# Small moves in the order of work of a fused attention and state-space kernel: constants, weights, one DMA, warm-up matmuls

## Chip, cores, metric

One core of one Trainium2 chip. The metric is the device time of one execution in microseconds (us); lower is better.

## The reference, cut to what matters

```python
x = x + two_attention_blocks(gn(x))      # windows of 7x7 ("b"), then a grid of 8x8 ("g")
x = x + s4d(gn(x))                       # x: (1, 32, 56, 56) float32

def tblock(x, ...):                      # run once as "b", once as "g", 4 heads of 8
    net = mha(x) + x                     # softmax(q k^T * 8**0.5 + bias) v, then a projection
    net = layernorm(net)
    return fc2(fc1(net)) + net

def s4d(x):                              # 32 channels, 3136 tokens, width 256
    h = x @ W_enc + b_enc
    K = 2 * Re(sum(C * Bd * exp(dtA * t)))      # 16 taps of each of 256 channels
    y = gelu(causal_conv(h, K) + D * h)
    g = y @ W_glu + b_glu
    h = layernorm(h + g[:256] * sigmoid(g[256:]))
    return h @ W_dec + b_dec
```

gn is a normalization of each of the 32 channels over the image.

## The kernel before, in words

Every engine has a program of its own, written out by hand; semaphores tie them together. Nothing is planned by a tool, so the order of the code is the order of work on each engine. The image has 3136 pixels. It is worked on in four stages.

1. **Head.** SyncE (SP) and ScalarE (ACT) issue the loads of the image in quarters (xq), of `sel` (a 128x128 table of picks) and of the image in windows (x1). VectorE (DVE) takes the statistics of the quarters (`group_norm_by_quarters`, from L1078), TensorE (PE) adds the four quarters of a channel with one matmul whose weights are `repeat32` (L1792), DVE makes mean and variance of it, ACT the factor `gr` (L824 to L829). `repeat32` is a sum of two parts of `sel` (L1199). `pick_sums` and `pick_tables` (L1199 to L1212) make other small tables of `sel`; `key_rows` (L1182 to L1193) makes `ones` without it. `keep_running(n)` (L1765) is n matmuls of zeros, which keep PE busy. The first weights, par_b, are loaded by GpSimd's (POOL's) queue at L475.
2. **Block "b"**: five groups of windows. In each, for group g, PE makes `turned_scores`, `values`, `project(g-1)`, `scores(g+1)`, `variance(g-1)`, `attend` in two halves, and `feed_forward` of the rows of group g-1. ACT makes the exponentials, DVE the row maxima (L1225) and the normalizations (L1266), POOL splits the normalized rows into two halves of 16 bits (`norm_halves`, L704 and L706), for which `feed_forward` waits (s_ynl).
3. **Block "g"**: the same with four groups (g = 0 to 3). Between its `norm_halves`, POOL makes the 16 taps of the state-space layer: `tap_powers(levels)`, four levels, each doubling the taps; `tap_weights` (products `gt`, L648, semaphore s_gt); `enc_weights` (L656, L658). PE turns `gt` around in `tap_weights` (8 transposes, L1772) in the last group, g = 3, between `variance` and `attend`; ACT copies the result (`tap_copy`, L953). At the end of "g" DVE adds each row to the image, turns it to image order and takes its statistics (L1277, L1285, L1302).
4. **S4D tail**: convolution (L1882), then for each of 7 chunks n (last = 6) the gated layer (L1917), its residual on DVE (L1512, L1519, `gated_residual(n, a)`), `residual_lo`, statistics of tokens, `token_scale(n-2)` (L1498: zt, waits for POOL's L779), `decoded_back(n-2)` on PE (L1968: turns zt back) and `output(n-2)`. For n = 6, `token_scale(4)` stands after `gated_residual(6, 1)`, and `decoded_back(4)` behind `decode(5)` and `mean_square_of_sum(5)`.

POOL's order around the change in block "g" is this:

```python
            first_tap()
            pool.dma_start(wglu[:, :, :], w_glu).then_inc(s_wg, 16)
            tap_powers((0, 1))
            norm_halves("g", 0)
            tap_powers((2, 3))
            tap_weights()
            norm_halves("g", 1)
            enc_weights()
            dec_weights()
```

Of the kernel before, what the change touches and what calls it, by code (L numbers as in the profile page):

```python
# [16 lines left out]
ALU = mybir.AluOpType  # L17
# [45 lines left out]
def vit_s4d_kernel(nc, x, x_win, consts, pick, stage_b, stage_g, s4d, w_glu, tab_b, tab_g, out):  # L63
    with ExitStack() as ctx:
# [401 lines left out]
        def _(pool):  # L466
# [7 lines left out]

            pool.dma_start(par["b"][0:96, 0:288], stage_b[0:96, 0:288]).then_inc(s_pb, 16)  # L475
            nc.gpsimd.memset(eps[:, :], 1e-5).then_inc(s_eps, 1)
# [176 lines left out]

            def enc_weights():

                nc.gpsimd.tensor_copy(wencst[:, :], s4("wenc", 96)).then_inc(s_we, 1)  # L656
                pool.wait_ge(s_we, 1)
                nc.gpsimd.tensor_tensor(wencst[64:96, :], p1[64:96, S4D_AT["wenc"][0]:S4D_AT["wenc"][0] + 256],  # L658
                                        wencst[64:96, :], ALU.subtract).then_inc(s_we, 1)

                pool.wait_ge(s_we, 2)
# [71 lines left out]
            pool.dma_start(wglu[:, :, :], w_glu).then_inc(s_wg, 16)  # L733
            tap_powers((0, 1))
            norm_halves("g", 0)
            tap_powers((2, 3))
            tap_weights()
            norm_halves("g", 1)
            enc_weights()
            dec_weights()  # L740
# [58 lines left out]
        def _(act):  # L799
            for q in range(2, 4):  # L800
                act.dma_start(xq[32 * q:32 * q + 32, :],
                              x_win[:, q * (PX // 4):(q + 1) * (PX // 4)]).then_inc(s_xq, 16)

            def image_piece(piece):
# [263 lines left out]
            last = NCH - 1  # L1068
# [8 lines left out]
        def _(dve):  # L1077
            def group_norm_by_quarters():  # L1078

                dve.wait_ge(s_xq, 64)  # L1080
                for i in range(2):
# [6 lines left out]
                                               in1=mean_q[:, 1:2], op0=ALU.mult, op1=ALU.add).then_inc(s_gn, 1)  # L1088
                pick_sums()
                dve.wait_ge(s_gnm, 1)  # L1090
# [90 lines left out]

            def key_rows():  # L1182

                nc.vector.memset(key_of[:, :, :], 0.0).then_inc(s_keyz, 1)
                dve.wait_ge(s_keyz, 1)
                for i, k in enumerate("bg"):
                    for w in range(2):
                        ins = nc.vector.memset(key_of[64 * w:64 * w + geometry(k)[1], i, w:w + 1], 1.0)
                ins.then_inc(s_key, 1)
                dve.wait_ge(s_key, 1)  # L1190
                for i in range(2):
                    ins = nc.vector.tensor_copy(ones[:, i, :].rearrange("p (r w d) -> p r w d", r=2, w=2),
                                                key_of[:, i, :].unsqueeze(1).unsqueeze(3).broadcast_to([128, 2, 2, 8]))  # L1193
                ins.then_inc(s_const, 1)

            def pick_sums():

                dve.wait_ge(s_sel, 16)
                nc.vector.tensor_tensor(repeat32[:, :], sel[:, 0:96], sel[:, 32:128], ALU.add).then_inc(s_const, 1)  # L1199
                residue = sel[:, 0:64]  # L1200
                nc.vector.tensor_reduce(head_of[:, :], residue.rearrange("p (a h j) -> p h a j", a=2, h=4), AX.XY,
                                        ALU.add)
                nc.vector.tensor_reduce(col_of[:, :], residue.rearrange("p (b j) -> p j b", j=8), AX.X, ALU.add)
                nc.vector.tensor_reduce(half_of[:, :], residue.rearrange("p (a l) -> p a l", a=2), AX.X,
                                        ALU.add).then_inc(s_const, 1)

            def pick_tables():

                dve.wait_ge(s_const, 3)
                nc.vector.tensor_scalar(negsel[:, :, :], head_of[:, :].unsqueeze(2).broadcast_to([128, HEADS, 64]),  # L1210
                                        -8.0, None, ALU.mult)
                nc.vector.scalar_tensor_tensor(out=mask[:, :].rearrange("p (j a) -> p j a", a=2),  # L1212
                                               in0=col_of[:, :].unsqueeze(2).broadcast_to([128, 8, 2]), scalar=0.125,
                                               in1=half_of[:, :].unsqueeze(1).broadcast_to([128, 8, 2]),
                                               op0=ALU.mult, op1=ALU.mult).then_inc(s_const, 1)

# [11 lines left out]
            def spread_max(k, g):  # L1228

                dve.wait_ge(s_mx[k], 2 * g + 2)  # L1230
                dve.wait_ge(s_const, 4)
                nc.vector.transpose(mxt[:, g % 2, :], mx[:, g % 2, :]).then_inc(s_mxt[k], 1)
# [122 lines left out]
            nc.vector.memset(fill[:, :], 0.0).then_inc(s_fill, 1)  # L1355
            key_rows()
            group_norm_by_quarters()
            for k in "bg":
                n = geometry(k)[2]
                if k == "b":  # L1360
                    window_f32(0)
                    window_lo(0)
                    spread_projection("b")
                    pick_tables()
                    dve.wait_ge(s_cst, 32)
# [163 lines left out]
            for n in range(NCH):  # L1529
                gated_residual(n, 0)  # L1530
                if 2 <= n < last:
                    token_scale(n - 2)
                gated_residual(n, 1)
                if n == last:
                    token_scale(n - 2)
                residual_lo(n)
# [13 lines left out]
        def _(pe):  # L1550
# [93 lines left out]
            def turned_scores(k, g, hp):  # L1644
# [15 lines left out]
                for j in range(nw):  # L1660
                    for i in range(2):
                        for w2, (r, j0, nj) in enumerate(strips[k][g]):
                            if j >= nj:
# [7 lines left out]
                                             start=False, stop=True, skip_group_check=True)  # L1671
                pe.wait_ge(s_const, 4)
                pe.wait_ge(s_mxe[k], g + 1)
# [114 lines left out]
            pe.wait_ge(s_fill, 1)  # L1788
            keep_running(9)
            pe.wait_ge(s_const, 2)  # L1790
            pe.wait_ge(s_gn, 3)
            nc.tensor.matmul(ps[0:96, 2, 0:2], repeat32[:, :], mean_q[:, :], start=True, stop=True).then_inc(s_gnm, 1)  # L1792
            keep_running(4)
            pe.wait_ge(s_gnr, 3)
            keep_running(5)
            pe.wait_ge(s_uhi["b"], 1)
            keep_running(3)
            for k in "bg":
# [19 lines left out]
                for g in range(groups[k]):  # L1818
# [12 lines left out]
                    if g < last:  # L1831
                        scores(k, g + 1, 1)
                    if g == last:
                        if k == "b":
                            fold_constant("g")
                        else:
                            pe.wait_ge(s_mx[k], 2 * groups[k])
                            tap_weights()
                    attend(k, g, 0)
                    for i in (8 + 4 * g, 9 + 4 * g):  # L1840
                        if i < 2 * n:
                            qk(k, i)
                    if k == "b" and g == last - 1:
                        pe.wait_ge(s_mx[k], 2 * groups[k])
                        fold("g")
                    keep_running(1)
# [146 lines left out]
            for n in range(NCH):  # L1993
# [7 lines left out]
                if 1 <= n < last:  # L2001
                    mean_square_of_sum(n - 1)
                if 2 <= n < last:
                    decoded_back(n - 2)
            decode(last - 1)
            mean_square_of_sum(last - 1)
            decoded_back(last - 2)
            decode(last)
# [92 lines left out]
```

## Time and profile before

| | |
|---|---|
| time, median of 3 runs | 222.04 us (221.85 to 224.07) |
| time of the profiled execution | 222.04 us |
| its span, from the first to the last instruction | 220.2 us |
| PE busy | 196.3 us (89%) |
| DVE, ACT, POOL busy | 151.0, 128.7, 102.7 us |
| chain that ended last, by engine | PE 63%, DVE 15%, ACT 8%, issue 6%, POOL 4%, DMA 2% |

The span starts with the first instruction of any engine; 1.84 us of the execution lie around it. The chain is followed back from the last instruction to what released each one. Times of rows are counted from the start of the span. A matmul's busy time has a part in which the next one already runs.

### The profile page before, as it was taken

The page shows a single profiled execution, that of the slowest core. Times are in us where ns is not written, and L with a number is a line of the kernel's source. Part 1 is how long each engine was busy: PE and PEld are TensorE (multiplying, and loading weights), DVE is VectorE, ACT ScalarE, POOL GpSimd, SP SyncE. Part 2 cuts the span into 40 slices and gives each one's busy share as a digit, 9 for nine tenths or more (in the row PEclk, how much of TensorE's full clock was granted, in tenths as well). Part 3 has the DMA queues.
Part 4 walks back from the last instruction along what each step waited for, and adds up shares of the span by engine and source line. Part 5 has one row for each costly group of instructions (what it writes and reads, how often), then busy time and mean ns, then how long its engine had stood idle before and what let it go on. Part 6 is the DMA issues. An engine that isn't in the chain of part 4 may idle for free.

```text
span 220.2 us, 6316 instructions
## 1 busy us (share of the span) xinstructions
PE 196.3 (89%) x2539; PEld 101.3 (46%) x2539; DVE 151.0 (69%) x300; ACT 128.7 (58%) x248; POOL 102.7 (47%) x221
## 2 busy tenths in 40 slices
PE   7688979898898489898979987999999999999994
PEld 2243534444553133344344443445555566665582
DVE  8696476947663774738969598992232668988883
ACT  2374886776474726556556709855556766566560
POOL 7257452637870321775787423510000356775550
PEclk9995599999999965999999999999999999999995
DMA  6853700000000000030000000271000000000000
GB/s 173 177 150 85 149 4 4 4 3 3 0 6 0 0 3 0 3 98 4 4 1 3 0 3 0 68 155 31 0 0 0 0 3 3 13 10 10 13 10 21
DMA packets 3841, 6.70 MB, mean 30 GB/s; under 512 B 1605, under 2 KB 2773, under 8 KB 3717
## 3 DMA queue, kind: packets, MB, share of 16 engines
q1 hardware_dynamic: 2581, 3.91, 7.7%
q0 software_dynamic: 560, 1.48, 2.6%
q10 hardware_dynamic: 672, 0.92, 1.7%
q8 instruction: 20, 0.33, 0.6%
q14 instruction: 8, 0.07, 0.1%
HBM read 4.53 MB, written 0.40 MB: 22 GB/s over the span
## 4 chain that ended last, share of the span: by engine, by line
PE 63%; DVE 15%; ACT 8%; issue 6%; POOL 4%; DMA 2%; POOLq 0%; SPq 0%; DVEq 0%; ACTq 0%
PE ps L1882 13%; PE ps L1917 12%; PE ps L1679 4%; PE ps L1765 4%; PE ps L1657 3%; DVE x L1285 3%; PE ps L1700 3%; PE ps L1723 3%; DMA sel<-pick 2%; PE ps L1735 2%; PE ps L1669 2%; PE ps L1639 2%; PE ps L1627 2%; DVE ks L1178 2%; DVE qs L1178 2%
## 5 line engine op out<-in xcount | busy, mean ns | idle before, releaser
L1765 PE MATMUL ps<-fill 128*128 128x512 f16 x90 | 27.1, 426 | 1.2 <-DVE fill L1355 1.2
L1225 DVE TENSOR_REDUCE mx<-ps 128x16 f32<-128x784 f32 (+3 forms) x18 | 15.8, 888 | 17.5 <-PE ps L1639 17.4
L885 ACT ACTIVATE pr<-ps 128x784 f32<-128x784 f32 (+3 forms) x18 | 13.7, 761 | 13.1 <-PE ps L1679 13.1
L768 POOL TENSOR_TENSOR pr<-pr 128x448 f16<-128x448 f32 x7 | 7.5, 1065 | 27.0 <-ACT pr L1064 27.0
L858 ACT CAST q_hi<-ps 128x392 f16<-128x392 f32 (+1 forms) x30 | 13.8, 512 | 10.6 <-PE ps L1593 10.2
L1040 ACT ACTIVATE pt<-ps,ybias 128x448 f32<-128x448 f32 x14 | 8.9, 636 | 12.9 <-PE ps L1882 12.0
L1285 DVE STREAM_TRANSPOSE x<-u 96x448 f32<-96x448 f32 (+4 forms) x12 | 13.9, 1154 | 2.0 <-ACT u L938 1.7
L1917 PE MATMUL ps<-vm_buf,wglu_hi 128*128 128x448 f16 x56 | 15.1, 352 | 0.0
L1882 PE MATMUL ps<-u4hi,gw_hi 128*128 128x448 f16 x56 | 12.9, 353 | 1.5 <-ACT u4hi L1022 1.5
L1765 PEld LDWEIGHTS ps<-fill 128*128 128x128 f16 x90 | 8.5, 108 | 11.6 <-issue 4.4
L1064 ACT CAST pr<-pr 128x448 f16<-128x448 f32 x14 | 7.9, 566 | 10.0 <-DVE pr L1519 10.0
L692 POOL TENSOR_TENSOR ust_g<-x,ust_g 32x448 f16<-32x448 f32 x5 | 5.1, 1025 | 18.0 <-ACT ust_g L947 17.9
L1467 DVE TENSOR_TENSOR vm_buf<-pt,qs 128x448 f16<-128x448 f32 x7 | 4.4, 624 | 13.3 <-ACT qs L1042 13.3
L1882 PE MATMUL ps<-u4hi,gw_lo 128*128 128x448 f16 x56 | 12.9, 352 | 0.0
L1178 DVE SCALAR_TENSOR_TENSOR qs<-q_hi,cst,ps 128x392 f16<-128x392 f16 (+1 forms) x15 | 9.7, 646 | 4.6 <-ACT q_hi L858 4.4
L1700 PE MATMUL ps<-pr,ones 128*32 128x196 f32 (+2 forms) x120 | 9.2, 381 | 4.0 <-DVE on L1255 4.0
L1882 PE MATMUL ps<-u4lo,gw_hi 128*128 128x448 f16 x56 | 11.7, 352 | 0.5 <-POOL u4lo L753 0.5
L1512 DVE SCALAR_TENSOR_TENSOR pt<-ps,p,pt 128x448 f32<-128x448 f32 x14 | 9.6, 683 | 3.4 <-ACT pt L1056 1.8
L898 ACT ACTIVATE den<-ps 128x196 f32<-128x196 f32 (+2 forms) x15 | 5.2, 349 | 10.3 <-PE ps L1705 10.3
L773 POOL TENSOR_TENSOR pr<-pr 128x448 f32<-128x448 f32 x6 | 6.8, 1130 | 9.4 <-ACT pr L1065 9.4
L1679 PE MATMUL ps<-mxe,negsel 64*49 64x392 f16 (+3 forms) x72 | 10.2, 365 | 0.7 <-DVE mxe L1239 0.7
L1255 DVE TENSOR_TENSOR on<-ps,rec 128x196 f32<-128x196 f32 (+2 forms) x15 | 5.6, 375 | 6.7 <-ACT rec L900 6.6
(275 smaller groups left out, 536.0 us busy)
## 6 DMA issues: line engine op xcount, KB each, us to landing
xr<-x SPq DMA_DIRECT2D x3, 392.0 KB, 5.5
wglu<-w_glu POOLq DMA_DIRECT2D x1, 512.0 KB, 3.7
x<-x_win SPq DMA_DIRECT2D x4, 112.0 KB, 3.3
out<-u SPq DMA_DIRECT2D x7, 56.0 KB, 1.6
x<-x_win SPq DMA_DIRECT2D x2, 168.0 KB, 5.6
u4hi<-ust_s SPq DMA_DIRECT2D x4, 84.0 KB, 2.5
par_g<-stage_g POOLq DMA_DIRECT2D x1, 274.5 KB, 3.2
x<-x_win ACTq DMA_DIRECT2D x2, 112.0 KB, 6.4
```

The source lines that it names most:

```text
L858: nc.scalar.copy(q_hi[:, i % 4, 0:cw], qk_bank(k, i)[:, 0:cw]).then_inc(s_qkhi[k], 1)
L885: nc.scalar.activation(dst[:, :, 0:cw], ps[:, 2:4, 0:cw], ACT.Exp).then_inc(s_exp[k], 1)
L1040: nc.scalar.activation(gy[n % 2][a], ps[:, i % 4, 0:CW], ACT.Gelu_apprx_tanh, bias=ybias[:, a:a + 1])
L1178: nc.vector.scalar_tensor_tensor(out=dst[:, r * cw:(r + 1) * cw], in0=q_hi[:, i % 4, 0:cw], scalar=const(low), in1=qk_bank(k, i)[:, 0:cw], ...
L1225: nc.vector.tensor_reduce(m[:, :, 0:n], ps[:, bank:bank + 2, 0:n * T].rearrange("p h (j m) -> p h j m", m=T), AX.X, ALU.max).then_inc(s_mx ...
L1285: nc.vector.transpose(x1[:, :].rearrange("p (c k) -> p k c", c=C)[:, first:last, :], u32[:, first * C:last * C].rearrange("p (k c) -> p k ...
L1512: nc.vector.scalar_tensor_tensor(out=ag[a], in0=ps[:, VALUE[a], 0:CW], scalar=s4("bglu")[:, a:a + 1], in1=sg[a], op0=ALU.add, op1=ALU.mult ...
L1679: ins = nc.tensor.matmul(ps[64 * w2:64 * w2 + T, 2 + hh, 0:nw * T].rearrange("p (w m) -> p w m", m=T), negsel[rows, 2 * hp + hh, 0:T], m[: ...
L1700: nc.tensor.matmul(ps[32 * h:32 * h + 32, 6, 256:256 + w], weights, p[:, h, first * T:last * T], start=True, stop=True)
L1765: nc.tensor.matmul(ps[:, 3, :], fill[:, 0:128], fill[:, :], start=True, stop=True)
L1882: ins = nc.tensor.matmul(ps[:, i % 4, 0:CW], wt[:, j, a * 128:(a + 1) * 128], ut[:, at:at + CW], start=(first and j == 0), stop=(last and ...
L1917: ins = nc.tensor.matmul(ps[:, bank, 0:CW], wt[:, b, o:o + 128], yt[b][:, c], start=(m == 0), stop=(m == 5))
```

## The change

It does the following. The load of par_b goes from POOL's queue to ACT's, behind the quarters. All small tables are made by one function `attention_constants`, ahead of the statistics of the quarters and behind the arrival of `sel`; `repeat32` is made after them; two waits on s_const become one on 2 in PE, and DVE's own wait goes to the end of the function. PE waits for `sel` ahead of 7 warm-up matmuls and issues 8 behind L1792, with no wait between them, in place of 9 ahead and 4, 5 and 3 behind. On POOL `tap_powers(1)` moves behind `norm_halves("g", 0)`, and `enc_weights` becomes a part of `tap_weights`, ahead of `norm_halves("g", 1)`. On PE `tap_weights` moves from group 3 to group 2 of block "g", between the two halves of `attend`. For n = 6 `token_scale(4)` moves ahead of `gated_residual(6, 1)` and `decoded_back(4)` ahead of `decode(5)`.

```diff
--- before.py
+++ after.py
@@ -472,7 +472,6 @@
                 ins.then_inc(s_pool, 1)
                 pool.wait_ge(s_pool, steps[0])
 
-            pool.dma_start(par["b"][0:96, 0:288], stage_b[0:96, 0:288]).then_inc(s_pb, 16)
             nc.gpsimd.memset(eps[:, :], 1e-5).then_inc(s_eps, 1)
             nc.gpsimd.memset(bt["b"][:, :, :], 0.0)
             nc.gpsimd.memset(bt["g"][:, :, :], 0.0).then_inc(s_btz, 1)
@@ -650,8 +649,6 @@
                         s4("wenct")[:, a * C:(a + 1) * C].unsqueeze(1).broadcast_to([128, TAPS, C]),
                         taps[:, a, :].unsqueeze(2).broadcast_to([128, TAPS, C]), ALU.mult)
                     ins.then_inc(s_gt, 1)
-
-            def enc_weights():
 
                 nc.gpsimd.tensor_copy(wencst[:, :], s4("wenc", 96)).then_inc(s_we, 1)
                 pool.wait_ge(s_we, 1)
@@ -731,12 +728,11 @@
                 grid_lo(r)
             first_tap()
             pool.dma_start(wglu[:, :, :], w_glu).then_inc(s_wg, 16)
-            tap_powers((0, 1))
+            tap_powers((0,))
             norm_halves("g", 0)
-            tap_powers((2, 3))
+            tap_powers((1, 2, 3))
             tap_weights()
             norm_halves("g", 1)
-            enc_weights()
             dec_weights()
             glu_weights()
             pool.wait_ge(s_wgs, 2)
@@ -800,6 +796,7 @@
             for q in range(2, 4):
                 act.dma_start(xq[32 * q:32 * q + 32, :],
                               x_win[:, q * (PX // 4):(q + 1) * (PX // 4)]).then_inc(s_xq, 16)
+            act.dma_start(par["b"][0:96, 0:288], stage_b[0:96, 0:288]).then_inc(s_pb, 16)
 
             def image_piece(piece):
 
@@ -1077,6 +1074,7 @@
         def _(dve):
             def group_norm_by_quarters():
 
+                nc.vector.tensor_tensor(repeat32[:, :], sel[:, 0:96], sel[:, 32:128], ALU.add)
                 dve.wait_ge(s_xq, 64)
                 for i in range(2):
                     ins = nc.vector.bn_stats(stats_q[:, i, :], xq[:, i * 392:(i + 1) * 392])
@@ -1086,7 +1084,6 @@
                 dve.wait_ge(s_gn, 2)
                 nc.vector.scalar_tensor_tensor(out=mean_q[:, 1:2], in0=mean_q[:, 0:1], scalar=mean_q[:, 0:1],
                                                in1=mean_q[:, 1:2], op0=ALU.mult, op1=ALU.add).then_inc(s_gn, 1)
-                pick_sums()
                 dve.wait_ge(s_gnm, 1)
                 nc.vector.tensor_scalar(negmean[:, 0:1], ps[0:96, 2, 0:1], -0.25, None, ALU.mult).then_inc(s_gn, 1)
                 dve.wait_ge(s_gn, 4)
@@ -1179,7 +1176,7 @@
                                                scalar=const(low), in1=qk_bank(k, i)[:, 0:cw], op0=ALU.mult,
                                                op1=ALU.add).then_inc(s_qks[k], 1)
 
-            def key_rows():
+            def attention_constants():
 
                 nc.vector.memset(key_of[:, :, :], 0.0).then_inc(s_keyz, 1)
                 dve.wait_ge(s_keyz, 1)
@@ -1187,32 +1184,26 @@
                     for w in range(2):
                         ins = nc.vector.memset(key_of[64 * w:64 * w + geometry(k)[1], i, w:w + 1], 1.0)
                 ins.then_inc(s_key, 1)
-                dve.wait_ge(s_key, 1)
-                for i in range(2):
-                    ins = nc.vector.tensor_copy(ones[:, i, :].rearrange("p (r w d) -> p r w d", r=2, w=2),
-                                                key_of[:, i, :].unsqueeze(1).unsqueeze(3).broadcast_to([128, 2, 2, 8]))
-                ins.then_inc(s_const, 1)
-
-            def pick_sums():
-
                 dve.wait_ge(s_sel, 16)
-                nc.vector.tensor_tensor(repeat32[:, :], sel[:, 0:96], sel[:, 32:128], ALU.add).then_inc(s_const, 1)
                 residue = sel[:, 0:64]
                 nc.vector.tensor_reduce(head_of[:, :], residue.rearrange("p (a h j) -> p h a j", a=2, h=4), AX.XY,
                                         ALU.add)
                 nc.vector.tensor_reduce(col_of[:, :], residue.rearrange("p (b j) -> p j b", j=8), AX.X, ALU.add)
                 nc.vector.tensor_reduce(half_of[:, :], residue.rearrange("p (a l) -> p a l", a=2), AX.X,
                                         ALU.add).then_inc(s_const, 1)
-
-            def pick_tables():
-
-                dve.wait_ge(s_const, 3)
+                dve.wait_ge(s_const, 1)
                 nc.vector.tensor_scalar(negsel[:, :, :], head_of[:, :].unsqueeze(2).broadcast_to([128, HEADS, 64]),
                                         -8.0, None, ALU.mult)
                 nc.vector.scalar_tensor_tensor(out=mask[:, :].rearrange("p (j a) -> p j a", a=2),
                                                in0=col_of[:, :].unsqueeze(2).broadcast_to([128, 8, 2]), scalar=0.125,
                                                in1=half_of[:, :].unsqueeze(1).broadcast_to([128, 8, 2]),
-                                               op0=ALU.mult, op1=ALU.mult).then_inc(s_const, 1)
+                                               op0=ALU.mult, op1=ALU.mult)
+                dve.wait_ge(s_key, 1)
+                for i in range(2):
+                    ins = nc.vector.tensor_copy(ones[:, i, :].rearrange("p (r w d) -> p r w d", r=2, w=2),
+                                              key_of[:, i, :].unsqueeze(1).unsqueeze(3).broadcast_to([128, 2, 2, 8]))
+                ins.then_inc(s_const, 1)
+                dve.wait_ge(s_const, 2)
 
             def row_max(k, g, hp):
 
@@ -1228,7 +1219,6 @@
             def spread_max(k, g):
 
                 dve.wait_ge(s_mx[k], 2 * g + 2)
-                dve.wait_ge(s_const, 4)
                 nc.vector.transpose(mxt[:, g % 2, :], mx[:, g % 2, :]).then_inc(s_mxt[k], 1)
                 dve.wait_ge(s_mxt[k], g + 1)
                 if g >= 2:
@@ -1353,7 +1343,7 @@
                                         ALU.subtract).then_inc(s_wdc, 1)
 
             nc.vector.memset(fill[:, :], 0.0).then_inc(s_fill, 1)
-            key_rows()
+            attention_constants()
             group_norm_by_quarters()
             for k in "bg":
                 n = geometry(k)[2]
@@ -1361,7 +1351,6 @@
                     window_f32(0)
                     window_lo(0)
                     spread_projection("b")
-                    pick_tables()
                     dve.wait_ge(s_cst, 32)
                 else:
                     for r in range(2):
@@ -1528,11 +1517,9 @@
             last = NCH - 1
             for n in range(NCH):
                 gated_residual(n, 0)
-                if 2 <= n < last:
+                if n >= 2:
                     token_scale(n - 2)
                 gated_residual(n, 1)
-                if n == last:
-                    token_scale(n - 2)
                 residual_lo(n)
                 if n >= 2:
                     output(n - 2)
@@ -1669,7 +1656,7 @@
                             nc.tensor.matmul(ps[64 * w2:64 * w2 + T, 2 + hh, j * T:(j + 1) * T],
                                              ks[hr, win], qs[hr, win],
                                              start=False, stop=True, skip_group_check=True)
-                pe.wait_ge(s_const, 4)
+                pe.wait_ge(s_const, 2)
                 pe.wait_ge(s_mxe[k], g + 1)
                 for i in range(2):
                     for w2 in range(2):
@@ -1786,15 +1773,11 @@
                 ins.then_inc(s_wdm, 1)
 
             pe.wait_ge(s_fill, 1)
-            keep_running(9)
-            pe.wait_ge(s_const, 2)
+            pe.wait_ge(s_sel, 16)
+            keep_running(7)
             pe.wait_ge(s_gn, 3)
             nc.tensor.matmul(ps[0:96, 2, 0:2], repeat32[:, :], mean_q[:, :], start=True, stop=True).then_inc(s_gnm, 1)
-            keep_running(4)
-            pe.wait_ge(s_gnr, 3)
-            keep_running(5)
-            pe.wait_ge(s_uhi["b"], 1)
-            keep_running(3)
+            keep_running(8)
             for k in "bg":
                 n = geometry(k)[2]
                 pe.wait_ge(s_ws[k], 3)
@@ -1830,19 +1813,18 @@
                         variance(k, g - 1)
                     if g < last:
                         scores(k, g + 1, 1)
-                    if g == last:
-                        if k == "b":
-                            fold_constant("g")
-                        else:
-                            pe.wait_ge(s_mx[k], 2 * groups[k])
-                            tap_weights()
+                    if k == "b" and g == last:
+                        fold_constant("g")
                     attend(k, g, 0)
                     for i in (8 + 4 * g, 9 + 4 * g):
                         if i < 2 * n:
                             qk(k, i)
-                    if k == "b" and g == last - 1:
+                    if g == last - 1:
                         pe.wait_ge(s_mx[k], 2 * groups[k])
-                        fold("g")
+                        if k == "b":
+                            fold("g")
+                        else:
+                            tap_weights()
                     keep_running(1)
                     if len(halves_of(k, g)) > 1:
                         attend(k, g, 1)
@@ -2000,11 +1982,10 @@
                 value_and_skip(n, 1)
                 if 1 <= n < last:
                     mean_square_of_sum(n - 1)
-                if 2 <= n < last:
+                if n >= 2:
                     decoded_back(n - 2)
             decode(last - 1)
             mean_square_of_sum(last - 1)
-            decoded_back(last - 2)
             decode(last)
             keep_running(2)
             decoded_back(last - 1)
```

## Rows read from the trace of the kernel before

**Rows 1.** The page's 40 slices of 5.5 us: PE busy and clock granted, in tenths

```profile
PE   7688979898898489898979987999999999999994
...
PEclk9995599999999965999999999999999999999995
```

**Rows 2.** Chain that ended last, head: start us, us, what

```profile
1.60 5.35 DMA sel<-pick
...
6.97 0.27 DVE repeat L1199
...
7.28 0.48 PE ps L1792 x2
```

**Rows 3.** Timeline of DVE, 0 to 13 us: start us, us, what

```profile
1.59 3.92 DVE L1192 COPY ones<-key_of 128x32 f32<-128x32 f32 x2
4.03 1.48 DVE L1082 BATCH_NORM_STATS2 stats_q<-xq 128x6 f32<-128x392 f32 x2
...
5.82 0.22 DVE L1087 SCALAR_TENSOR_TENSOR mean_q<-mean_q 128x1 f32<-128x1 f32 x1
...
7.44 0.21 DVE L1204 TENSOR_REDUCE half_of<-sel 128x2 f32<-128x64 f16 x1
...
11.54 0.27 DVE L1210 TENSOR_SCALAR negsel<-head_of 128x256 f16<-128x256 f32 x1
```

**Rows 4.** Timeline of POOL, 0 to 13 us: its last memset

```profile
5.31 0.14 POOL L486 MEMSET u4lo<- 128x20 f16 x1
```

**Rows 5.** Timeline of PE, 0 to 13 us: the first warm-up matmuls

```profile
1.18 4.02 PE L1765 MATMUL ps<-fill 128*128 128x512 f16 x9 [1.18 <-DVE fill L1355]
```

**Rows 6.** DMA issues by line: KB each, us from issue to landing

```profile
par_b<-stage_b POOLq DMA_DIRECT2D x1, 108.0 KB, 5.0
```

**Rows 7.** Timeline of PE at 17 us, in brackets idle time and releaser

```profile
17.43 0.81 PE L1593 MATMUL ps<-ust_b,wst_b 96*128 96x392 f16 x2 [0.98 <-POOL ust_b L683]
```

**Rows 8.** Windows: us, PE, PEld, DVE, ACT, POOL busy, PEclk, DMA share, GB/s

```profile
17.00:17.50 0.50, 0.07 (x1) 0.10 (x2) 0.50 (x3) 0.00 (x0) 0.42 (x2) 0.65 0.10 16
```

**Rows 9.** Groups by form, PE, first 17.2 to 27.4 us, then 28 to 40 us

```profile
L1700 PE MATMUL ps<-pr,ones 128*32 128x196 f32 x8 | 0.9, 535 | 0.0
...
L1700 PE MATMUL ps<-pr,ones 128*32 128x196 f32 x24 | 1.6, 341 | 0.8 <-DVE on L1255 0.8
```

**Rows 10.** Timeline of POOL, 96 to 116 us

```profile
96.66 0.22 POOL L492 TENSOR_TENSOR tmp<-vre,tk 128x16 f32<-128x16 f32 x1
...
99.58 0.23 POOL L499 TENSOR_SCALAR tk<-tk 128x8 f32<-128x8 f32 x1
101.69 0.55 POOL L704 CAST yn<-yn 64x448 f16<-64x448 f32 x1 [1.88 <-issue]
...
110.47 2.05 POOL L648 TENSOR_TENSOR gt<-p,taps 128x512 f32<-128x512 f32 x2
112.69 0.55 POOL L704 CAST yn<-yn 64x448 f16<-64x448 f32 x1 [0.17 <-DVE yn L1266]
...
114.42 0.47 POOL L656 CAST wencst<-p 96x256 f16<-96x256 f32 x1
...
115.74 0.73 POOL L674 TENSOR_SCALAR wdg<-p 128x32 f32<-128x32 f32 x2
```

**Rows 11.** Timeline of PE, 110 to 142 us

```profile
112.11 0.39 PE L1765 MATMUL ps<-fill 128*128 128x512 f16 x1
...
114.84 0.35 PE L1753 MATMUL ps<-yn,affz_hi_g 128*96 128x448 f16 x1
...
119.76 1.09 PE L1772 MATMUL ps<-cst,gt 128*128 128x128 f32 x8
```

**Rows 12.** Timeline of DVE, then of POOL, 202 to 210 us

```profile
202.99 1.01 DVE L1498 TENSOR_TENSOR zt<-zs,rs 112x128 f32<-112x128 f32 x1
...
209.78 0.68 DVE L1512 SCALAR_TENSOR_TENSOR pt<-ps,p,pt 128x448 f32<-128x448 f32 x1 [0.21 <-PE ps L1917]
...
209.32 1.04 POOL L784 TENSOR_TENSOR q_hi<-pr,q_hi 128x448 f16<-128x448 f32 x1
```

## The prediction

> **What bounds the kernel now.** Read the slices of the page first [rows 1]: PE is busy eight or nine tenths of nearly every slice, and in slices 4 and 5 and again in 15 and 16 its granted clock is half. So any wait of PE costs, and so does a fall of its clock. Then the chain of waits at the head [rows 2]: the landing of `sel` (issued at 1.60, landed at 6.95 us) is followed by 0.27 us for `repeat32` and by the sums on PE at 7.28; all of the normalization hangs on that. By then the statistics of the quarters are done, since DVE made them from 4.03 to 6.04 us while it waited for `sel` [rows 3]. Third, the timelines of POOL and PE in block "g": POOL's products `gt` end at 112.52 and its split of the normalized rows begins at once, at 112.69 [rows 10]; PE issues the feed-forward of those rows at 114.84 [rows 11]. POOL is just in time there, with 0.17 us to spare. Last, DVE's and POOL's timelines in the tail [rows 12].
>
> **The head.** What was done beside the wait for `sel` now stands behind it. From 6.95 us DVE does in turn: three sums of `sel`, two tables, two copies of `ones`, `repeat32`, the statistics. Four such operations (`repeat32` and three sums) took from 6.97 to 7.65, 0.68 us; without `repeat32` about 0.50 [rows 2, 3]. The two tables are about 0.5 (two of 0.27, nearly one after the other), the copies 0.2 by estimate (see below), `repeat32` 0.2. That makes 8.4 us. The two statistics showed 1.48 us, and from their start to the end of L1087 it was 2.01 [rows 3]; part of it was shared with what held the copies, so I take 1.6. The sums on PE then start at 10.0 to 10.1 in place of 7.28: **2.8 us**. PE's seven warm-up matmuls start only at 6.97 and take 7 x 4.02/9 = 3.1 us at the low clock [rows 5], so PE is free at 10.1: no further cost, but no slack. The least is 2.0 (if `sel` lands up to a microsecond earlier, because POOL's queue no longer moves bytes beside it), the most 3.4 (statistics at their full 2.01, and the other rows as they stand). Everything later waits for the normalization, so all of this is on the path.
>
> The copies of `ones` are shown as 3.92 us, but they ended at 5.51, as the statistics did, which began long after them, and POOL's memsets ended at 5.45 [rows 3, 4]. I read this as DVE held by POOL, and behind 7 us POOL has nothing to do. If the copies were slow by themselves, 3.7 us would be added.
>
> The Trainium skill (SBUF — State Buffer, Who interferes with whom) says that copies may enter a mode that needs the port pair shared with GpSimd, and that the one who comes second waits in full. By that the copies are short after the move, and the sum has 0.2; by the row's duration alone it would have 3.9.
>
> The load of par_b [rows 6] took 5.0 us from POOL's queue, issued at 1.3. On ACT's it is issued near 1.6 and is wanted 2.8 us later than before: nothing. The loads behind it on ACT's queue start later by that one issue (an image piece, constants, the rest of par_b, two more pieces), each wanted 2.8 us later too: nothing. POOL's own work behind it only starts earlier. The tables and the waits on s_const that go from DVE's later program freed no time, as DVE waited there for ACT: nothing.
>
> **The clock behind the head.** Before, the clock was high until 17.15 us (0.65 of full between 17.0 and 17.5 [rows 8]), then half until the end of slice 5; PE had been idle 0.98 us ahead of 17.43 [rows 7]. Now 8 matmuls of zeros end about 2 us before the first real matmul, where 12 reached right up to it. The clock can fall before the first scores rather than behind them. The same matmul is 535 ns at the low and 341 at the high clock [rows 9]; if some 1 us of PE's time on the path ahead of 17 us (an estimate) is longer by 535/341, that is half a microsecond. I take **0.5 us**, with -1 and +1.5 as ends (the low stretch may end one group earlier or later with respect to the work).
>
> **Block "g".** Level 1 of the powers took 99.81 - 96.66 = 3.15 us, start to start about 3.2. Before, it ended ahead of the 1.88 us in which POOL waited for the rows of group 0, so it was under cover; now POOL is idle there from about 96.6 to 101.69, and level 1 stands behind. So `gt` ends at 112.5 + 3.2 = 115.7. The two operations for the encoder (114.42 to 115.74, 1.3 us) stand ahead of the split of group 1, which begins at 117.05 in place of 112.69 and ends at 118.7 in place of 114.35 [rows 10]. PE's feed-forward waits for it: 118.75 in place of 114.84, **3.9 us**. On PE the new place of `tap_weights` waits for `gt`: after the fill at 112.11 nothing runs until 115.7, then 8 transposes (1.09), `attend` and fills reach 118.5 [rows 11]. Both ways meet within 0.3 us, so neither mends the other. Queued behind that wait are the second half of `attend`, so ACT's inverse, DVE's product, the feed-forward and all residual rows; DVE works these one after another to the end of the block, so nothing is caught up. The transposes leave group 3, a relief of 1.09 us, but the feed-forward of group 2 waits for POOL's split of group 2 there, not for PE: I credit nothing (at best 1.0). Ends: 2.8 and 4.2.
>
> **The clock in block "g".** PE now stands still for 3.5 us, where the longest idle time near was about 1 us and the clock stayed high. The clock fell in this trace after less [rows 7, 8]. If it falls, the stretch from `attend` to `variance` of group 2, some 7 us of PE's time on the path, is longer by about 535/341 for as long as the low clock lasts: at most 3.9 us, at least nothing. I take half: **1.9 us**.
>
> The Trainium skill (TensorE: Matmul & The Clock Gate, HAM oscillation — how this bites in real kernels) says that waits between bursts of matmuls throttle the engine again, so that each burst starts cold. By it this term is over zero; without it the sum would be 1.9 us less.
>
> **The tail.** `token_scale(4)` now stands ahead of `gated_residual(6, 1)`. In the chunks before, where it has this place, it took 1.01 us and ended just behind POOL's subtraction; now it would start near 209.5, under POOL's subtraction of 209.32 to 210.36 [rows 12], and end at 210.5. `gated_residual(6, 1)` starts there and not at 209.78: 0.7 us, which runs through ACT's cast, `residual_lo` and the token statistics to the end. PE waits the same 0.7 for zt. **0.7 us**, from 0 (if DVE makes it up) to 1.2.
>
> **Sum.** 2.8 + 0.5 + 3.9 + 1.9 + 0.7 = 9.8 us. The span goes from 220.2 to 230.0, the time with the 1.84 us around it to 231.8 (the profiled execution's time is the median of the runs, 222.04).
>
> **Rivals.** (A) The forecast: both waits and a clock that falls behind the second: 231.8, its own range 229.8 to 234. Chance 0.50. (B) The clock holds in block "g" and behind the head: 222.04 + 2.8 + 3.9 + 0.7 = 229.4, down to 227.6 with the lower ends. For it: the clock held through most of the kernel. Against it: never through so long a stop. Chance 0.26. (C) The clock stays low through the rest of block "g", as it did for two slices each time [rows 1], or the copies of `ones` are slow of themselves: 231.8 + 2.0 or + 3.7, 233.8 to 235.5. Chance 0.13. (D) The gap on POOL is smaller than I think: the split of group 0 comes earlier with the shift, and `gt` is hardly waited for. Then the head and the tail are left: 222.04 + 2.8 + 0.5 + 0.7 = 226.0. Against it: `gt` is a chain of dependent operations that starts where it did. Chance 0.05. (E) Not slower: the shifted head spares the two low stretches. PE is busy 0.85 of those four slices, 18.7 us; at 341/535 it would be 6.7 us shorter [rows 1, 9]. With B's sum of 7.4 that is 222.7; it decides from the point where the clock in slices 4, 5, 15 and 16 is full. Against it: the sparse matmuls that precede both falls are still there. Chance 0.05. The last 0.01 is that the order of waits gains something not seen.
>
> **How the numbers follow.** About 1% can be told from no change here. Slower by over 1%: A to D, 0.94. Within 1%: E, 0.05. Faster: 0.01. The range 227.6 to 235.2 holds A, B and most of C.
>
> **What would show it.** Right: L1792 near 10.1 us; `ones` under 0.3 us each; an idle time of 3.5 us ahead of L1772, put down to POOL's `gt`; level 1 of the powers behind the split of group 0; half clock in a slice behind L1772; L1498 of chunk 4 taking 1 us, ahead of the last residual. Wrong: L1792 before 9 us or after 11; an idle time under 2 us ahead of L1772; a PEclk row without a new 5; slices 4 and 5 at full clock.

## The result and the profile after

The changed kernel takes 230.3 us (median of 4 runs, 227.8 to 231.3), the kernel before 222.3; the ratio is 1.032 (95% interval 1.026 to 1.037). A ratio here compares runs timed side by side and leaves out those more than 1.5% above the fastest of their kernel, so it is not the quotient of the two medians (1.036), and the loss is 7.1 us by the ratio and 8.0 by the medians. The profiled execution took 230.15 us with a span of 228.3, 8.1 more than before. The forecast was 231.8, range 227.6 to 235.2.

The page's slices, to be held against [rows 1] (a slice is now 5.7 us):

```profile
PE   0859989899896669898849877999999999999985
...
PEclk9985599999999985999958999999999999999985
```

The first slice of PE is empty, and there is a new low clock in slices 21 and 22, around an idle time (the 4 of slice 21). The low stretches in slices 4 and 5 and in 15 and 16 are still there.

The head: first the chain that ended last (start us, us, what), then PE's and DVE's timelines.

```profile
1.61 4.17 DMA sel<-pick
5.91 3.15 PE ps L1752 x7
```

```profile
5.91 3.15 PE L1752 MATMUL ps<-fill 128*128 128x512 f16 x7 [5.91 <-DMA sel<-pick]
8.85 0.37 PE L1779 MATMUL ps<-mean_q,repeat 128*96 128x2 f32 x2
9.08 1.89 PE L1752 MATMUL ps<-fill 128*128 128x512 f16 x8
13.01 0.82 PE L1580 MATMUL ps<-ust_b,wst_b 96*128 96x392 f16 x4 [2.04 <-DVE ust_b L1166]
```

```profile
5.80 0.22 DVE L1189 TENSOR_REDUCE head_of<-sel 128x4 f32<-128x64 f16 x1 [4.25 <-DMA sel<-pick]
...
6.64 0.26 DVE L1203 COPY ones<-key_of 128x32 f32<-128x32 f32 x2
6.94 0.26 DVE L1077 TENSOR_TENSOR repeat<-sel 128x96 f32<-128x96 f16 x1
7.12 1.03 DVE L1080 BATCH_NORM_STATS2 stats_q<-xq 128x6 f32<-128x392 f32 x2
...
8.43 0.22 DVE L1085 SCALAR_TENSOR_TENSOR mean_q<-mean_q 128x1 f32<-128x1 f32 x1
```

The sums on PE, L1779, start at 8.85 us in place of 7.28 [rows 2]. DVE's work behind `sel` took 5.80 to 8.65, 2.85 us, where 3.05 were forecast; but `sel` landed at 5.78, not 6.95. So the sums came before 9 us, which the prediction had named as a sign of being wrong. The end of the fills, not DVE's, released L1779: the warm-up is the last thing waited for. The two copies of `ones` are 0.26 us now, and the statistics 1.03 in place of 1.48 [rows 3]. The first real matmul (L1580, L1593 before) is at 13.01, and was at 11.53: **+1.5 us**, and the same shift stands at the end of block "b".

Block "g", POOL's timeline and PE's, against [rows 10, 11]:

```profile
97.16 0.23 POOL L498 TENSOR_SCALAR tk<-tk 128x8 f32<-128x8 f32 x1
103.07 0.55 POOL L701 CAST yn<-yn 64x448 f16<-64x448 f32 x1 [5.67 <-issue]
...
115.07 2.33 POOL L647 TENSOR_TENSOR gt<-p,taps 128x512 f32<-128x512 f32 x2
117.35 0.39 POOL L653 CAST wencst<-p 96x256 f16<-96x256 f32 x1
...
118.55 0.55 POOL L701 CAST yn<-yn 64x448 f16<-64x448 f32 x1
119.18 1.03 POOL L703 TENSOR_TENSOR yn<-yn 64x448 f16<-64x448 f32 x1
```

```profile
112.92 0.63 PE L1692 MATMUL ps<-pr,vm_buf 128*32 128x64 f32 x32
117.54 1.94 PE L1759 MATMUL ps<-cst,gt 128*128 128x128 f32 x8 [3.99 <-POOL gt L647]
...
121.93 0.35 PE L1740 MATMUL ps<-yn,affz_hi_g 128*96 128x448 f16 x1
```

POOL sits idle 5.67 us where 1.88 were, with level 1 behind it. PE stands still 3.99 us for the products. The transposes take 1.94 us, not 1.09: the clock is low. The split of group 1 ended at 120.21, but PE only reached the feed-forward at 121.93, 7.09 us later than before; 1.5 of it is the head's shift, so **+5.6 us**. Windows of the same trace (us, then busy time of PE, PEld, DVE, ACT, POOL, then the granted clock) show where the clock came back:

```profile
120.00:121.00 1.00, 1.00 (x28) 0.76 (x28) 0.00 (x0) 0.00 (x0) 0.90 (x4) 0.50 0.00 0
...
121.50:122.00 0.50, 0.50 (x3) 0.22 (x2) 0.00 (x0) 0.47 (x2) 0.50 (x1) 0.77 0.15 33
122.00:123.00 1.00, 1.00 (x9) 0.50 (x8) 0.83 (x2) 0.14 (x1) 0.92 (x2) 1.00 0.00 0
```

The convolution starts at 141.89; it started at 134.97, +6.9 us. The last 1.2 of 8.1 us come in the tail. DVE's timeline there, and PE's, against [rows 12]:

```profile
216.43 1.01 DVE L1487 TENSOR_TENSOR zt<-zs,rs 112x128 f32<-112x128 f32 x1
217.37 0.67 DVE L1501 SCALAR_TENSOR_TENSOR pt<-ps,p,pt 128x448 f32<-128x448 f32 x1
```

```profile
217.50 0.56 PE L1950 MATMUL ps<-cst,zt 112*32 112x112 f32 x4 [0.63 <-DVE zt L1487]
...
221.20 1.63 PE L1907 MATMUL ps<-cst,pr 128*112 128x1 f32 x8
```

Scaling chunk 4 took 1.01 us, until 217.44, under POOL's work, and the last residual started behind it. L1907 is 1.63 us where the same group at the high clock was 0.93: the clock fell before it. That fall isn't the tail's edit. In a trace of the head's edits alone the same group is slow too, and in one of the tail's edits alone, which ends later, it is not:

```profile
213.37 1.63 PE L1913 MATMUL ps<-cst,pr 128*112 128x1 f32 x8
```

```profile
214.05 0.93 PE L1923 MATMUL ps<-cst,pr 128*112 128x1 f32 x8
```

### The profile page after: what moved, and what is told of

Read it like the earlier page. It is cut to its first block, busy times and chain, and to the rows that moved or that the text cites. A ratio compares the mean times of both kernels' runs of the same rounds, so it can differ in the third digit from the quotient of the medians.

```text
span 228.3 us, 6295 instructions
## 1 busy us (share of the span) xinstructions
PE 196.2 (86%) x2533; PEld 103.2 (45%) x2533; DVE 148.5 (65%) x300; ACT 128.2 (56%) x248; POOL 102.7 (45%) x220
## 3 DMA queue, kind: packets, MB, share of 16 engines
q1 hardware_dynamic: 2581, 3.91, 7.3%
q10 hardware_dynamic: 784, 1.03, 2.0%
## 4 chain that ended last, share of the span: by engine, by line
PE 59%; DVE 14%; issue 9%; POOL 8%; ACT 7%; DMA 2%; SPq 0%; DVEq 0%; POOLq 0%; ACTq 0%
PE ps L1864 13%; PE ps L1899 12%; PE ps L1752 3%; PE ps L1666 3%; DVE qs L1175 2%; PE ps L1644 2%; DVE ks L1175 2%; PE ps L1626 2%; PE ps L1687 2%; PE ps L1710 2%; PE ps L1656 2%; PE ps L1614 2%; DMA sel<-pick 2%; DVE x L1275 2%; PE ps L1935 2%
## 5 line engine op out<-in xcount | busy, mean ns | idle before, releaser
L1752 PE MATMUL ps<-fill 128*128 128x512 f16 x84 | 25.0, 416 | 5.9 <-DMA sel<-pick 5.9
L1216 DVE TENSOR_REDUCE mx<-ps 128x16 f32<-128x784 f32 (+3 forms) x18 | 15.9, 889 | 17.6 <-PE ps L1626 17.6
L882 ACT ACTIVATE pr<-ps 128x784 f32<-128x784 f32 (+3 forms) x18 | 13.7, 759 | 13.3 <-PE ps L1666 13.3
L1752 PEld LDWEIGHTS ps<-fill 128*128 128x128 f16 x84 | 7.8, 107 | 14.3 <-issue 9.0
L701 POOL CAST yn<-yn 64x392 f16<-64x392 f32 (+2 forms) x7 | 3.5, 500 | 18.8 <-issue 10.5
```

What stands on the lines that cost most here:

```text
L882: nc.scalar.activation(dst[:, :, 0:cw], ps[:, 2:4, 0:cw], ACT.Exp).then_inc(s_exp[k], 1)
L1216: nc.vector.tensor_reduce(m[:, :, 0:n], ps[:, bank:bank + 2, 0:n * T].rearrange("p h (j m) -> p h j m", m=T), AX.X, ALU.max).then_inc(s_mx ...
L1752: nc.tensor.matmul(ps[:, 3, :], fill[:, 0:128], fill[:, :], start=True, stop=True)
```

## The experiments

The kernels run on are the kernel before with the edits named, unless said. Each was timed side by side with the kernel before; ratios have their 95% interval. Single executions of one kernel differ by a microsecond or two, also in the clock: the half clock of slices 15 and 16 lasted 10.2 us in the trace before, and 3.4 in that of `b_turn_early`, whose edit lies behind it. So within one block, times are counted from a matmul just ahead of it, and totals are given beside them.

**One stage at a time.** `a_head` has the change's edits up to the warm-up, `a_block_g` those of POOL and PE in block "g", `a_tail` those of the last chunk.

> The kernel before with the head's parts of the change alone (the load of par_b on ScalarE's queue, constants ahead of the statistics, warm-up behind the pick table). My theory: the head costs 1.5 us whatever follows; the sums on TensorE at 8.8 to 9.0 us in place of 7.3, the pick table landing near 5.8 us, and the time 223.8 (+1.5; between +1 and +2.2 by the clock). Rival: the forecast's 2.8 us were right and the profile was a lucky one: sums at 10.0 us, time 225.3.

> The kernel before with the parts in block g alone (level 1 of the powers and the encoder's weights ahead of the second split, the transposes in group 2). Theory: 3.4 us of waiting for the products and about 2 us by the low clock behind them: +4 to +6 us, 227.5; TensorE idle 3.5 to 4 us ahead of the transposes. Rival: the wait depends on the shifted head, and alone the block costs under 3 us.

> The kernel before with the tail's parts alone (scaling and turning back of chunk 4 earlier). Theory: the stall of 0.7 us under GpSimd's subtraction is passed to the end, +0.7, and the low clock reaches the last chunk, up to +0.5 more: 223.0. Rival: the earlier turn back frees the end and nothing is lost: within 0.3 us of before.

| kernel | ratio | interval | times 222.5 us |
|---|---|---|---|
| head alone | 1.0044 | 1.0003 to 1.0085 | +1.0 |
| block "g" alone | 1.0296 | 1.0259 to 1.0332 | +6.6 |
| tail alone | 1.0044 | 1.0011 to 1.0077 | +1.0 |

The three add up to 8.6 us, and the whole measured 7.1 with an interval of 5.9 to 8.3: within their errors the same. In the head's run the sums started at 9.16 us, `sel` having landed at 6.08. Block "g" cost more than I expected, and without the head's shift, so the wait there does not depend on it:

```profile
116.57 1.94 PE L1769 MATMUL ps<-cst,gt 128*128 128x128 f32 x8 [3.99 <-POOL gt L648]
```

In the tail the expected +0.7 and the measured +1.0 (0.2 to 1.7) do not differ.

**Parts of block "g".**

```diff
-            tap_powers((0, 1))
+            tap_powers((0,))
             norm_halves("g", 0)
-            tap_powers((2, 3))
+            tap_powers((1, 2, 3))
```

> The kernel before with level 1 of the powers behind the split of group 0, nothing else. Theory: level 1 leaves its cover, so the split of group 1 starts 3.2 us later and the feed-forward 3.0 us later: 225.3, up to 1.5 us more if the clock falls in TensorE's idle time there. Rival: the wait needs the transposes in group 2; without them the feed-forward's delay is taken up by VectorE's rows, under 1 us.

> The kernel before with only the transposes moved to group 2. Theory: the products are there at 112.5 us, 0.3 us behind the matmuls ahead of them, so TensorE fills an idle time with the transposes and the clock holds: within 0.4 us of before, 222.6. Rival: the move itself is the cost, +2 us or more.

> The kernel before with only the encoder's weights ahead of the split of group 1. Theory: the split is 1.3 us later, the feed-forward 0.9: 223.5. Rival: hidden, 222.6.

Level 1 alone: 1.0278 (1.0236 to 1.0320), +6.2 us. The transposes alone: 0.9982 (0.9945 to 1.0018). The encoder's weights alone: 1.0024 (0.9992 to 1.0056). So level 1 carries nearly the whole of block "g", and I had expected half of that from it. Its PE timeline suggests why (this profiled execution took 232.06 us, 3 over the kernel's median, so the rows show where the time went, not how much of it is typical):

```profile
111.00 0.97 PE L1735 MATMUL ps<-sq,cst 128*64 128x448 f32 x2
...
116.04 0.61 PE L1765 MATMUL ps<-fill 128*128 128x512 f16 x2
119.42 0.58 PE L1753 MATMUL ps<-yn,affz_hi_g 128*96 128x448 f16 x1 [2.78 <-POOL yn L706]
...
126.34 1.75 PE L1735 MATMUL ps<-sq,cst 128*64 128x448 f32 x2
```

The idle time is shorter, 2.78 us, and stands ahead of the feed-forward; the clock falls at its end, at 119.0, and stays low to about 129 us, so the variance takes 1.75 us and not 0.94. In the changed kernel the clock fell 1.4 us into the stop, at 114.9, and was high again at 122. Counted from the variance ahead (111.00, and 109.34 before), the feed-forward is 2.9 us later and the end of the block 7.2. In this trace the shorter wait thus cost about as much, as more of its low clock lay behind it; that this is so in the other executions is not shown, though the total of 6.2 us fits it.

**The clock by itself.** The kernel of `a_block_g`, with matmuls of zeros in the idle time:

```diff
+                            keep_running(16)
                             tap_weights()
```

> The kernel with block g's parts (as the second experiment), and 16 matmuls of zeros ahead of the transposes, in the time in which TensorE waited. Theory: the clock stays high, the transposes take 1.1 us and the feed-forward starts when the split ends, 1.8 us earlier than without the fills: 226.8. Rival: the low clock cost nothing as the split bound anyway: 228.6, as without them.

1.0140 (1.0098 to 1.0181), 226.2 us; without the fills it was 228.6. By the ratios, of the 6.6 us 3.5 are the low clock (1.0296 - 1.0140 = 0.0156 of 222.5, with an error of about 1.2) and 3.1 the wait; by the two medians the clock is 2.5. The traces put it lower. The first matmul of the variance ahead of the wait and the first of the convolution, in the kernel before, in `a_block_g` and with the fills:

```profile
109.34 0.97 PE L1735 MATMUL ps<-sq,cst 128*64 128x448 f32 x2
...
134.97 0.93 PE L1882 MATMUL ps<-u4hi,gw_hi 128*128 128x448 f16 x4 [1.53 <-ACT u4hi L1022]
```

```profile
109.73 0.97 PE L1732 MATMUL ps<-sq,cst 128*64 128x448 f32 x2
...
140.99 0.93 PE L1878 MATMUL ps<-u4hi,gw_hi 128*128 128x448 f16 x4 [1.52 <-ACT u4hi L1019]
```

```profile
109.49 0.97 PE L1732 MATMUL ps<-sq,cst 128*64 128x448 f32 x2
...
139.14 0.93 PE L1879 MATMUL ps<-u4hi,gw_hi 128*128 128x448 f16 x4 [1.53 <-ACT u4hi L1019]
```

From one to the other it takes 25.6, 31.3 and 29.7 us: 5.6 more than before without the fills, 4.0 with them. So here the **wait is 4.0 us and the low clock 1.6**. That the low clock costs something is shown by both; its size lies between 1.6 and 3.5 us, and is left open. The lines with the fills:

```profile
112.28 3.63 PE L1762 MATMUL ps<-fill 128*128 128x512 f16 x16
116.24 1.09 PE L1769 MATMUL ps<-cst,gt 128*128 128x128 f32 x8 [0.34 <-POOL gt L648]
...
119.15 0.36 PE L1750 MATMUL ps<-yn,affz_hi_g 128*96 128x448 f16 x1 [0.26 <-POOL yn L704]
```

The transposes are 1.09 us again, and the feed-forward waits for the split, not for PE. The rival, that the clock cost nothing since the split bound anyway, is out.

**From the other side.** The changed kernel with level 1 put back:

```diff
-            tap_powers((0,))
+            tap_powers((0, 1))
             norm_halves("g", 0)
-            tap_powers((1, 2, 3))
+            tap_powers((2, 3))
```

> The changed kernel with level 1 of the powers back ahead of the split of group 0, all else as changed. Theory: level 1 is the one part of block g that costs (3.2 us and the low clock behind it), so 5 us of the 8 come back: 225.2, TensorE's idle time ahead of the transposes under 1 us, no low clock behind 110 us. Rival: with the transposes and the encoder's weights in their new places half of it stays: 227.5.

1.0017 (0.9978 to 1.0056). More comes back than expected: by the ratio nothing of the loss is left that can be measured. Its 12 runs fall in two groups, six at 222.4 to 223.1 us and six at 224.3 to 226.9; their median is 223.7, 1.2 over the kernel before, which leaves room for the head's and the tail's microsecond each. In its trace it is 26.2 us from the variance ahead of the transposes to the convolution, where it was 31.2 in the changed kernel and 25.6 before: the 5 us that were expected. The idle time ahead of the transposes:

```profile
112.16 1.06 PE L1759 MATMUL ps<-cst,gt 128*128 128x128 f32 x8 [0.47 <-POOL gt L647]
```

**Parts of the head.** `a_load` moves only the load of par_b; `c_constants` only the constants; `c_pick_first` is `a_load` with `sel` issued first:

```diff
+            sp.dma_start(sel[:, :], pick).then_inc(s_sel, 16)
             for q in range(2):
                 sp.dma_start(xq[32 * q:32 * q + 32, :],
                              x_win[:, q * (PX // 4):(q + 1) * (PX // 4)]).then_inc(s_xq, 16)
-            sp.dma_start(sel[:, :], pick).then_inc(s_sel, 16)
```

> The kernel before with only the load of par_b moved to ScalarE's queue. Theory: the pick table lands about 1.1 us earlier, since GpSimd's queue no longer moves bytes beside it, and the sums on TensorE start near 6.2 us in place of 7.3: -1.0 us, 221.2. Rival: the image piece behind it on ScalarE's queue lands later and becomes the next wait, or the landing is chance: no change, 222.2.

> The kernel before with only the constants made ahead of the statistics; the load of par_b stays on GpSimd's queue and the warm-up as it was. Theory: the pick table lands at 6.9 us, so the sums on TensorE start at 9.8 us in place of 7.3, the 2.5 us of which the changed kernel wins 1.1 back by the load: 224.3. The copies of ones are under 0.3 us. Rival: the early landing does not come from the load's queue: sums near 8.8 us here too, 223.4.

> The load of par_b on ScalarE's queue, and the pick table's load the first on SyncE's queue, ahead of the quarters. Theory: the table lands before the statistics are done and the sums on TensorE start near 6.0 us, 0.4 earlier than with the load alone; then the image piece (8.7 us) and the bias tables (11.5 us) are next: 221.5, faster than before by 0.5 us. Rival: the quarters land later by as much, no change against the load alone, 221.9.

With the load alone the ratio is 0.9982 (0.9957 to 1.0008): `sel` lands at 6.07 and the sums start at 6.41, but no gain in the total can be told, where 1.0 us was expected; in the trace PE waits 1.00 us at 13.47 for the bias tables, a wait that was 0.35 before.

```profile
6.41 0.48 PE L1792 MATMUL ps<-mean_q,repeat 128*96 128x2 f32 x2 [1.21 <-DVE repeat L1199]
...
13.47 0.33 PE L1627 MATMUL ps<-bt_b,sel 128*128 128x392 f16 x1 [1.00 <-POOL bt_b L551]
```

The constants alone: 1.0106 (1.0069 to 1.0142), +2.4 us, and the sums at 10.05 with `sel` at 7.05 (the profiled execution took 227.7 us, 2.5 over the median, with PE at half clock from 7.7 us, but the sums wait for DVE and not for PE):

```profile
10.05 0.45 PE L1784 MATMUL ps<-mean_q,repeat 128*96 128x2 f32 x2 [5.25 <-DVE mean_q L1088]
```

That is the forecast's 2.8 us: it holds where the load stays on POOL's queue. The early landing comes with the load's move and not by chance: in the four traces with the load on ACT's queue and `sel` behind the quarters, `sel` landed at 5.8 to 6.1 us, in the nine with it on POOL's at 6.5 to 7.7. What in the move does it is open. On ACT's queue the load is issued at 1.65 us and not at 1.27, and the loads behind it 0.5 us later; no run here held these apart from the queue.

With `sel` first the ratio is 0.9934 (0.9893 to 0.9975), and the medians of all runs are 221.75 and 222.47 us: faster than the kernel before, by 1.5 us by the ratio and 0.7 by the medians. That it is faster than the load's move alone (221.85 us) is not shown: the rival of the expectation stands. Its sums start at 6.25, 0.16 earlier than with the load alone, as the chain now runs through the quarters:

```profile
1.64 2.82 DMA xq<-x_win
4.49 1.05 DVE stats_q L1083 x2
5.56 0.22 DVE mean_q L1086
6.25 0.48 PE ps L1793 x2
```

**The tail by its half.**

> The kernel before with only the scaling of chunk 4 ahead of the last residual on VectorE; TensorE's turning back stays behind the decoding. Theory: the stall of 0.7 us under GpSimd's subtraction is the cost, so it is the same as both parts together: 223.0. Rival: TensorE's own wait for the scaled rows carries it, and this alone is as before, 222.4.

1.0030 (0.9997 to 1.0063), against 1.0044 for both halves; by the total alone neither a loss nor a difference between the two is certain. In the traces DVE's order is enough: here too the scaling took 1.01 us, from 209.68, and the last residual started at 210.61. From the first residual of the chunk to the last it is 2.26 us here and 2.25 with both halves, where it was 1.61: about 0.65 us more in both. That PE's earlier wait adds anything is not shown.

## Why the prediction came out as it did

The time was inside the range, and rival (A), both waits and a clock that falls behind the second, is what happened. The loss was 9.8 us by the forecast, 8.1 in the profile and 7.1 by the ratio; by the ratio the time is 229.1 (1.0318 x 222.04), below (A)'s own range. The forecast is high for the head and the clock behind it by 1.8 us, and low for the tail by 0.5, which by luck hides a part of that. Step by step:

- **Head, 2.8 forecast, 1.5 in the profile, 1.0 alone (0.1 to 1.9).** The work behind `sel` was right (2.85 us). The step that missed is the price of nothing for the load's move: it made `sel` land 1.2 us earlier. I had it only as the lower end ("if `sel` lands up to a microsecond earlier"). The tie between warm-up and DVE was seen, and PE came last, by 0.2 us.
- **The clock behind the head, 0.5 forecast, nothing to be seen.** The half clock began at 15.9 us rather than at 17.15 (windows of the same trace), ahead of the first scores as forecast, and lasted 13.7 us in place of 10.2; but the shift stayed 1.5 us to the end of block "b". The mechanism came, its cost did not; why not is open.
- **Block "g", 3.9 + 1.9 forecast, 5.4 in the profile of the whole, 6.6 alone.** The wait was 4.0 us by the traces with and without the fills and 3.1 (2.2 to 4.0) by the ratio; the clock was 1.6 by the traces and 3.5 by the ratios. So neither term is shown to be off. The 1.9 was taken as half of an upper bound: that it comes near is luck. The stop of PE was 3.99 us and not 3.5. Level 1 as the cause is shown twice, alone and put back. The encoder's 1.3 us, which I added in full to the split, cost 0.5 us alone (1.2 at the upper end of its interval).
- **Tail, 0.7 forecast, 1.2 in the profile, 1.0 alone.** The stall was as worked out (0.65 us in two traces); the low clock in the last chunk came on top in this trace, and not by the tail's edit.
- **The copies of `ones`.** They were short, so the worst price did not come. But with only the load moved they took 0.39 us where they still stood beside POOL's memsets, which had begun earlier:

```profile
1.59 0.39 DVE L1192 COPY ones<-key_of 128x32 f32<-128x32 f32 x2
```

With `sel` first it was 0.39 us again, and in the eight traces with the load on POOL's queue and the copies in their old place 3.91 or 3.92. So the memsets as such are not enough to hold them; whether it was the load's issue on POOL or the order in which the two engines came is open. What POOL had under way when the copies came at 1.59, in the trace before and with the load moved:

```profile
1.27 0.69 POOL L475 DMA_DIRECT2D par_b<-stage_b  x1 [0.84 <-POOLq L2094]
```

```profile
1.21 0.53 POOL L477 MEMSET bt_g<- 128x512 f16 x1
```

The Trainium skill (SBUF — State Buffer, Who interferes with whom) says that whoever issues first gets the shared ports for its whole instruction, and the other is blocked. By that rule the copies come second in both traces, and wait until 1.74 with the load moved and until 1.96 before. With the load moved the trace agrees (0.39 us, against 0.26 in the changed kernel); before, one such wait doesn't give the 3.9 us, which end with the last memset. No run here moved the load behind the memsets.

- **The clock.** The Trainium skill (TensorE: Matmul & The Clock Gate, HAM oscillation — how this bites in real kernels) says that waits between bursts throttle the engine again. By that rule each kernel with a stop of PE in group 2 should run on at the low clock; the three traces agree (half clock for 6.8 us or more, from within the stop on), and filling the stop gave 1.6 to 3.5 us back.

## What to carry to other kernels

An engine's idle time ahead of a wait is where its independent work is free: POOL's level 1 cost nothing there and 6 us behind it, as it held up the next thing on POOL's critical path. A stop of PE of 3 to 4 us is to be priced at its length and, on top, at the low clock that follows (1.6 to 3.5 us here); if it can't be removed, matmuls of zeros in it win back that second part. A load moved from one queue to another can change when the loads beside it land, so look at what small table is waited for first.

## What was not expected of the hardware

Moving one load of 108 KB from POOL's queue to ACT's made a 32 KB load on SP's queue land about 1.0 us earlier (4.2 to 4.5 us after its issue in four traces, 4.9 to 6.0 in nine). And the low clock behind a stop of 2.78 us of PE lasted about 10 us in its one trace, behind one of 3.99 us about 4 in two: the length of the stop alone does not set the length of what follows. Last, the half clock around slices 15 and 16 lasted between 3.4 and 17.1 us in the fourteen traces, and 3.4, 3.4, 6.8 and 10.2 us in `b_enc_early`, `b_turn_early`, `b_level_one` and the kernel before, which are the same up to there.
